# Edge sort of a graph network: counting, record copies and the first part's places arranged over three engines

### What does this kernel compute?

```python
edge_index = jnp.stack([src, dst])
x = x + _L0_gnn_ref(_layernorm(x, axis=-1), edge_weight, src, dst)   # segment_sum(values[:, None] * x[col], row)
x = x + _L0_ffn_ref(_layernorm(x, axis=-1)[None], ...)[0]             # experts
x = x + _L1_gnn_ref(_layernorm(x, axis=-1), edge_index, ...)         # attention over the same edges, summed by src
x = x + _L1_ffn_ref(_layernorm(x, axis=-1)[None], ...)[0]             # LSTM over 6250 nodes
```

### What was edited?

Of the 49 block counts VectorE makes the first 18, two in flight and written as bf16. ScalarE makes what the other 31 need: for each block boundary the sum of the signs of `hi - b + 0.5`, whose differences VectorE halves into counts. GpSimd writes the three columns of the edge records, and prepares constants. The places of the first part (60 columns) come from one running sum over a grid of 49 x 61 elements that is restarted at each block, a multiplication and a reduction over the blocks; the grid lies in `X`, so the load of `x` now waits until the first part is placed. The other six parts are placed as before.

```diff
--- before.py
+++ after.py
@@ -163,12 +163,19 @@
     START = [sum(ITS[:c]) for c in range(PARTS)]
     W = max(ITS) * SU
     ROOT_AT = 5
+    DB = 18
+    C0 = ITS[0] * SU
     src = sb("src_i", [P, EC], I32)
     hi_i = sb("hi_i", [P, EC], I32)
     hi = sb("hi", [P, EC])
     dst = sb("dst_i", [P, EC], I32)
     ew = sb("ew_in", [P, EC])
-    in_all = sb("in_all", [P, EC])
+    in_all = sb("in_all", [P, 2, EC], BF16)
+    signs = sb("signs", [P, EC], BF16)
+    above = sb("above", [P, NB + 1])
+    split = sb("split_at", [P, NB])
+    grid = [g["X"][:, :, :].rearrange("p b d -> p (b d)")[:, k * NB * (C0 + 1):(k + 1) * NB * (C0 + 1)] for k in range(3)]
+    keep, seen, order = (t.rearrange("p (b c) -> p b c", b=NB) for t in grid)
     in_b = sb("in_b", [P, W + REST], I32)
     rank = sb("rank", [P, W + REST])
     pos = sb("pos", [P, W + REST])
@@ -196,6 +203,7 @@
         "edges_loaded", "x_loaded", "records_cleared", "sort_consts", "sort_step", "bucket_counted", "bucket_summed", "item_step", "s_bw", "edges_placed",
         "scatter_staged", "ln0_step", "ln0_rooted", "y_stored"))
     pads = g["started"]
+    signed, hi_made, recorded, gridded = sem("bucket_signed"), sem("hi_made"), sem("records_made"), sem("first_places")
     with nc.Block() as block:
         @block.sync
         def _(sp):
@@ -219,10 +227,22 @@
             pool.wait_ge(ready, 3)
             pool.affine_select(out=upper[:, :], in_=upper[:, :], compare_op=ALU.is_gt, fill=0.0, base=0,
                                pattern=[[1, P]], channel_multiplier=-1).then_inc(ready, 1)
+            pool.iota(split[:, :], [[1, NB]], base=0, channel_multiplier=0, allow_small_or_imprecise_dtypes=True).then_inc(ready, 1)
+            pool.wait_ge(ready, 5)
+            nc.gpsimd.tensor_scalar(split[:, :], split[:, :], -1.0, 0.5, ALU.mult, ALU.add).then_inc(ready, 1)
+            pool.memset(above[:, NB:NB + 1], -float(EC)).then_inc(ready, 1)
+            pool.memset(grid[0], 1.0).then_inc(ready, 1)
+            pool.wait_ge(ready, 8)
+            pool.memset(keep[:, :, 0], 0.0).then_inc(ready, 1)
             pool.memset(zero[:, :], 0.0).then_inc(cleared, 1)
             pool.wait_ge(cleared, 1)
             for k in range(WAYS):
                 pool.dma_start(g["rec"][k].rearrange("(p r) f -> p (r f)", p=P), zero[:, :]).then_inc(g["scattered"][k], 16)
+            pool.wait_ge(loaded, 96)
+            pool.wait_ge(hi_made, 1)
+            nc.gpsimd.tensor_scalar(g["REC"][:, :, 0], src[:, :], 1.0, None, ALU.add).then_inc(recorded, 1)
+            nc.gpsimd.tensor_copy(g["REC"][:, :, 1], dst[:, :]).then_inc(recorded, 1)
+            nc.gpsimd.tensor_copy(g["REC"][:, :, 2], ew[:, :]).then_inc(recorded, 1)
             with pool.Fori(0, FULL) as i:
                 for u in range(SU):
                     h, k, turn = u // SH, u % WAYS, u // WAYS
@@ -245,8 +265,8 @@
 
         @block.tensor
         def _(pe):
-            pe.wait_ge(ready, 4)
-            pe.wait_ge(counted, NB)
+            pe.wait_ge(ready, 9)
+            pe.wait_ge(counted, DB + 2)
             nc.tensor.matmul(counts_ps[:, 0:NB], upper[:, :], cnt[:, :], start=True, stop=True)
             nc.tensor.matmul(g["ps"][1][:, 0:NB], ones[:, :], cnt[:, :], start=True, stop=True).then_inc(summed, 1)
 
@@ -263,6 +283,13 @@
                         act.wait_ge(g["scattered"][k], t * (16 * per) + (it - 1) * (16 * per) + 16 * (1 + (h + 1) * per // 2))
                     stage_half(t + it, h)
 
+            act.wait_ge(ready, 9)
+            act.wait_ge(hi_made, 2)
+            for b in range(DB, NB):
+                if b > DB:
+                    act.wait_ge(signed, b - DB)
+                nc.scalar.activation(signs[:, :], hi[:, :], ACT.Sign, bias=split[:, b:b + 1], accum_out=above[:, b:b + 1]).then_inc(signed, 1)
+            act.wait_ge(recorded, 3)
             for c in range(PARTS):
                 act.wait_ge(placed, c + 1)
                 if c == 0:
@@ -292,19 +319,23 @@
             link(vec.memset(dst[ER:P, EF:EC], 0))
             link(vec.memset(ew[ER:P, EF:EC], 0.0))
             link(vec.memset(pos[:, :], 0.0))
-            vec.memset(g["X"][:, NB - 1:NB + 1, :], 0.0).then_inc(pads, 1)
             dve.wait_ge(loaded, 96)
-            link(vec.tensor_single_scalar(hi_i[:, :], src[:, :], 7, ALU.arith_shift_right))
-            link(vec.tensor_copy(hi[:, :], hi_i[:, :]))
-            dve.wait_ge(ready, 4)
-            with dve.Fori(0, NB) as b:
-                vec.tensor_scalar(in_all[:, :], hi[:, :], item[:, ds(b, 1)], 0.0, ALU.is_equal, ALU.add,
-                                  accum_out=cnt[:, ds(b, 1)]).then_inc(counted, 1)
-                dve.wait_ge(counted, b + 1)
-
-            link(vec.tensor_scalar(g["REC"][:, :, 0], src[:, :], 1.0, None, ALU.add))
-            link(vec.tensor_copy(g["REC"][:, :, 1], dst[:, :]))
-            link(vec.tensor_copy(g["REC"][:, :, 2], ew[:, :]))
+            vec.tensor_single_scalar(hi_i[:, :], src[:, :], 7, ALU.arith_shift_right).then_inc(hi_made, 1)
+            dve.wait_ge(hi_made, 1)
+            vec.tensor_copy(hi[:, :], hi_i[:, :]).then_inc(hi_made, 1)
+            dve.wait_ge(hi_made, 2)
+            dve.wait_ge(ready, 9)
+            for b in range(DB):
+                if b >= 2:
+                    dve.wait_ge(counted, b - 1)
+                vec.tensor_scalar(in_all[:, b % 2, :], hi[:, :], item[:, b:b + 1], 0.0, ALU.is_equal, ALU.add,
+                                  accum_out=cnt[:, b:b + 1]).then_inc(counted, 1)
+            vec.tensor_tensor(seen[:, :, 1:C0 + 1], hi[:, 0:C0].rearrange("p (b c) -> p b c", b=1).to_broadcast([P, NB, C0]),
+                              item[:, 0:NB].rearrange("p (b c) -> p b c", c=1).to_broadcast([P, NB, C0]), ALU.is_equal).then_inc(gridded, 1)
+            dve.wait_ge(signed, NB - DB)
+            vec.tensor_tensor(cnt[:, DB:NB], above[:, DB:NB], above[:, DB + 1:NB + 1], ALU.subtract).then_inc(counted, 1)
+            dve.wait_ge(counted, DB + 1)
+            vec.tensor_scalar(cnt[:, DB:NB], cnt[:, DB:NB], 0.5, None, ALU.mult).then_inc(counted, 1)
             dve.wait_ge(summed, 1)
             link(vec.tensor_copy(tot[:, :], g["ps"][1][:, 0:NB]))
             link(vec.tensor_scalar(tot_i[:, :], tot[:, :], float(2 * P - 1), None, ALU.add))
@@ -315,8 +346,28 @@
             link(vec.tensor_scalar(first[:, :], first[:, :], float(P), -1.0, ALU.mult, ALU.add))
             link(vec.tensor_tensor(off[:, :], first[:, :], counts_ps[:, 0:NB], ALU.add))
 
+            def finish_place(c, a, w):
+                link(vec.tensor_copy(pos_i[:, 0:w], pos[:, 0:w]))
+                link(vec.tensor_single_scalar(col_i[:, 0:w], pos_i[:, 0:w], 7, ALU.arith_shift_right))
+                link(vec.tensor_single_scalar(pos_i[:, 0:w], pos_i[:, 0:w], P - 1, ALU.bitwise_and))
+                vec.scalar_tensor_tensor(out=g["POS"][:, a:a + w], in0=pos_i[:, 0:w], scalar=float(NI), in1=col_i[:, 0:w],
+                                         op0=ALU.mult, op1=ALU.add).then_inc(placed, 1)
+                dve.wait_ge(placed, c + 1)
+
+            vec.tensor_copy(seen[:, :, 0], off[:, :]).then_inc(gridded, 1)
+            dve.wait_ge(gridded, 2)
+            vec.tensor_tensor_scan(grid[2], grid[0], grid[1], 0.0, ALU.mult, ALU.add).then_inc(gridded, 1)
+            dve.wait_ge(gridded, 3)
+            vec.tensor_copy(off[:, :], order[:, :, C0]).then_inc(gridded, 1)
+            vec.tensor_tensor(keep[:, :, 1:C0 + 1], order[:, :, 1:C0 + 1], seen[:, :, 1:C0 + 1], ALU.mult).then_inc(gridded, 1)
+            dve.wait_ge(gridded, 5)
+            vec.tensor_reduce(pos[:, 0:C0], keep[:, :, 1:C0 + 1].rearrange("p b c -> p c b"), AX.X, ALU.add).then_inc(gridded, 1)
+            dve.wait_ge(gridded, 6)
+            finish_place(0, 0, C0)
+            vec.memset(g["X"][:, NB - 1:NB + 1, :], 0.0).then_inc(pads, 1)
+
             def place(c, a, w):
-                base = c * NB * 4
+                base = (c - 1) * NB * 4
                 with dve.Fori(0, NB) as b:
                     vec.tensor_single_scalar(in_b[:, 0:w], hi[:, a:a + w], item[:, ds(b, 1)], ALU.is_equal).then_inc(s_item, 1)
                     dve.wait_ge(s_item, b * 4 + (base + 1))
@@ -326,14 +377,9 @@
                     vec.tensor_copy(off[:, ds(b, 1)], rank[:, w - 1:w]).then_inc(s_item, 1)
                     vec.copy_predicated(pos[:, 0:w], in_b[:, 0:w], rank[:, 0:w]).then_inc(s_item, 1)
                     dve.wait_ge(s_item, b * 4 + (base + 4))
-                link(vec.tensor_copy(pos_i[:, 0:w], pos[:, 0:w]))
-                link(vec.tensor_single_scalar(col_i[:, 0:w], pos_i[:, 0:w], 7, ALU.arith_shift_right))
-                link(vec.tensor_single_scalar(pos_i[:, 0:w], pos_i[:, 0:w], P - 1, ALU.bitwise_and))
-                vec.scalar_tensor_tensor(out=g["POS"][:, a:a + w], in0=pos_i[:, 0:w], scalar=float(NI), in1=col_i[:, 0:w],
-                                         op0=ALU.mult, op1=ALU.add).then_inc(placed, 1)
```

(6 more changed lines are left out.)

### What does the profiler show before the change?

One profiled execution on the slowest core, in us unless ns is written; L12 is line 12 of the kernel. 1 busy time (PEld: TensorE's weight loads), 2 busy tenths in 40 slices (PEclk: granted clock), 3 DMA queues, 4 the chain that ended last, 5 costly groups with the idle time before them and its releaser, 6 DMA issues. The chain is left out here.

```text
span 23141.9 us, 1177012 instructions
## 1 busy us (share of the span) xinstructions
PE 18698.2 (81%) x481492; PEld 14253.0 (62%) x481597; DVE 11630.1 (50%) x42071; ACT 8321.5 (36%) x40155; POOL 7751.8 (33%) x12838
## 2 busy tenths in 40 slices
PE   0000555578888777899999999999999999999998
PEld 0000333353334666588888888888888888888886
DVE  6600333347776555555555555555555555555555
ACT  0000000028885111144444444444444444444443
POOL 4776777517777777300000000000000000000000
PEclk9999777789999888899999999999999999999999
DMA  1001333300001333300000000000000000000000
GB/s 38 1 1 34 100 105 105 72 13 2 2 2 40 99 99 99 90 2 2 2 2 2 2 2 2 2 2 2 2 2 2 2 2 2 2 2 2 2 2 13
DMA packets 371799, 554.40 MB, mean 24 GB/s; under 512 B 178954, under 2 KB 256174, under 8 KB 370350
## 3 DMA queue, kind: packets, MB, share of 16 engines
q0 software_dynamic: 263728, 455.21, 7.6%
q1 hardware_dynamic: 108030, 98.71, 1.3%
HBM read 493.23 MB, written 60.22 MB: 24 GB/s over the span
## 5 line engine op out<-in xcount | busy, mean ns | idle before, releaser
L1315 PE MATMUL banks<-ls_xp,ls_sel 128*128 128x64 f32 x37500 | 5512.4, 283 | 73.4 <-DVE ls_w L1382 10.4
L1302 POOL TENSOR_TENSOR ls_d<-ls_tf,ls_cell 128x2 f32<-128x2 f32 x6250 | 1233.9, 197 | 12029.8 <-ACT ls_tf L1346 12029.8
L1315 PEld LDWEIGHTS banks<-ls_xp,ls_sel 128*128 128x128 f32 x37500 | 4657.7, 191 | 844.0 <-issue 188.8
L1330 PE MATMUL banks<-ls_w,ls_ht 128*2 128x64 f32 x200000 | 3933.3, 219 | 0.0
L472 PE MATMUL banks<-ag_rows,ag_pick 128*128 128x256 f32 x3328 | 1208.4, 527 | 3113.9 <-DMA ag_rows<-y_table,ag_idx 3088.9
L1388 DVE STREAM_TRANSPOSE ls_f_cols<-banks 128x64 f32<-128x64 f32 x6250 | 1559.1, 249 | 3355.8 <-PE banks L1324 3355.8
L1346 ACT ACTIVATE ls_tf<-ls_f_cols 128x2 f32<-128x2 f32 x6250 | 1281.3, 205 | 5279.7 <-DVE ls_f_cols L1388 5279.7
L1330 PEld LDWEIGHTS banks<-ls_w,ls_ht 128*2 128x2 f32 x200000 | 3095.4, 85 | 0.0
L472 PEld LDWEIGHTS banks<-ag_rows,ag_pick 128*128 128x128 f32 x3328 | 832.7, 262 | 3489.0 <-DMA ag_rows<-y_table,ag_idx 2486.8
L1335 PE MATMUL banks<-ls_w,ls_ht 128*2 128x64 f32 x100000 | 2536.2, 219 | 0.0
L1324 PE MATMUL banks<-ls_w,ls_ht 128*1 128x64 f32 x100000 | 2522.0, 218 | 0.0
(11 more groups left out here) (292 smaller groups left out, 20587.1 us busy)
## 6 DMA issues: line engine op xcount, KB each, us to landing
ag_rows<-y_table,ag_idx POOLq DMA_INDIRECT x1664
mx_rows<-alpha_dst_table,mx_idx POOLq DMA_INDIRECT x1664
at_rows<-wh_table,at_idx POOLq DMA_INDIRECT x1664
projections<-xp_out SPq DMA_DIRECT2D x49, 512.0 KB, 2.6
rec_table<-st_rec,st_idx POOLq DMA_INDIRECT x1563, 2.1
ls_xp<-projections SPq DMA_DIRECT2D x1250, 20.0 KB
rec_table<-zero POOLq DMA_DIRECT2D x5, 2496.0 KB, 23.0
rec_part<-rec_table SPq DMA_DIRECT2D x5, 2496.0 KB, 20.4
```

Of the source, the lines that this page charges most:

```text
L1315: x = nc.tensor.matmul(bank[:, 0:HD], sel[:, u, :], xp[:, b, lo:lo + HD], start=True, stop=False)
L1330: m = nc.tensor.matmul(banks_ig[s][32 * j:32 * j + 2, 0:HD], ht[:, v, c, 1 - r:3 - r], w[:, c, j, lo:lo + HD], start=False, stop=(r, c) == ...
```

### How fast was the old version?

| | before |
|---|---|
| median of three runs | 23155.67 us |
| span of the profiled execution (the profile has no other time of it) | 23141.9 us |
| mean granted TensorE clock | 0.954 |
| TensorE busy | 18698.2 us (81%) |
| VectorE busy | 11630.1 us (50%) |
| ScalarE busy | 8321.5 us (36%) |
| GpSimd busy | 7751.8 us (33%) |

### Faster or slower?

The kernel now needs 0.59% less time.

| | before | after |
|---|---|---|
| median of four runs | 23154.07 us | 23016.74 us (23008.32 to 23029.98) |
| ratio, 95% interval | | 0.9941, 0.9928 to 0.9954 |
| span of the profiled execution | 23141.9 us | 23006.6 us |
| mean granted TensorE clock | 0.954 | 0.954 |
| first / last start of the scatter's main loop | 211.5 / 2264.4 us | 91.2 / 2144.5 us |

The change made the kernel 137 us faster by the medians and 135 us by the two profiled executions.

A forecast was written before the change was run, and what follows sets the result against it. GpSimd's gapless stream of indirect DMAs was taken to set the end, so its earlier start counts: 23156 - 118 + 2 = 23040 us, with 23000 to 23080 us in 8 cases of 10.

The forecast's parts named there:

- The stream's start: First indirect DMA of GpSimd's scatter: at about 94 us instead of 211.5, 118 us sooner.
- ScalarE's 31 passes: Block counts on ScalarE: about 1.8 us a pass, 56 us in all, from 16 to about 72 us.
- VectorE's 18: Block counts left on VectorE: 18 of 1.84 us, ending near 50 us.
- Halving, matmuls and offsets: Work between the counts and the first part's placing: about 5 us added.
- The scan over 2989 elements: Running sum that places the first part: at most 2.7 ns an element, 8 us.
- the multiplication: Step on the grid in placing the first part: 1.4 ns each for 2940 elements, 4 us.
- The reduction: Reduction in placing the first part: 1.4 ns each for 2940 elements, 4 us.
- The end of the part: Last work on the first part before the first DMA: about 1 us.
- The load of x beside the first scatters: Load of x during the scatter's start: can delay some scatters, charged 2 us.
- The placing of the later parts: Placing the parts after the first: keeps its distance to the scatter stream, since both move by the same amount.
- follows in order: Everything after GpSimd's DMA stream: follows it in order, so the earlier first DMA is what counts, 118 us.
- The strongest rival: LSTM stretch one per cent slower through another granted clock: gives back 144 us, time 23184 us; slower overall given 0.03.

The follow-up runs named there:

- counting side of the change alone: Changed kernel with the first part placed block by block and x loaded at the start, as before; counts split and records on GpSimd kept: 23093.26 us, ratio 0.9965.
- placing side alone: Changed kernel with all 49 counts and the record copies back on VectorE; scan over the grid and late load of x kept: 23093.72 us, ratio 0.997.

### Why the prediction came out where it did

The main cause: the scatter's stream of 1560 indirect DMAs on GpSimd, 2053 us long, bounds the sort, and the change let it begin 120.3 us sooner (91.2 instead of 211.5 us). Its last DMA went out 119.9 us sooner, and the program ended 135 us sooner by the profile, 137 us by the medians. With 116 us of needless VectorE passes put before the offsets of the changed kernel, the time went back to 23139 us against 23155 us of the kernel before, and the interval of their ratio includes no difference. With the counting side of the change alone the stream began 55 us sooner and the median fell by 62 us, with the placing side alone 58 us sooner and 61 us. So the head start is the gain, and it passes to the end about one to one.

Point by point:

- The stream's start was forecast at 94 us, it was 91.2. The forecast was that ScalarE's 31 passes, not VectorE's 18, end the counts, at 72 us. They did, at 69.5: 1.72 us a pass, forecast 1.8. VectorE was done with its counts at 46.5 us, forecast 50. Halving, matmuls and offsets took 3.6 us where 5 were given.
- The scan over 2989 elements took 6.4 us under a bound of 8, the multiplication 3.2 of 4. The reduction was under-sized, 5.8 us where 4 was given: it took 1.96 ns an element, the multiplication over as many elements 1.09. It reads the grid across, with 61 elements between two neighbours. The Trainium skill, in "SBUF — State Buffer" under "Specifications (TRN2)", says that the cachelines have 16 bytes and that each cross to a new line pays a penalty; a step of 61 f32 elements crosses into a new one at every element. The trace agrees with it in direction, but no run here reduced the same elements in a row, so this is not shown apart from the price of a reduction as such. The end of the part was given 1 us and took 2.3, from the end of the reduction at 88.9 us to the first DMA. That the sum came within 3 us of the measured start is in part luck: terms that were 6 us too large together stand against these two, 3 us too small.
- The load of x beside the first scatters was charged 2 us. It delayed one DMA by 0.8 us and three by 0.1 to 0.2 us, and the stream's wait for the second part swallowed most of it (7.56 down to 6.51 us). With the late load of x put alone into the kernel before, the last DMA of the scatter went out at 2261.8 us, not after 2264.4.
- The placing of the later parts was forecast to keep its distance to the stream. It did: no other wait for staged places appeared, and the stream's length changed by 0.4 us.
- The fall to 23017 us instead of 23040 holds about 2 us from the earlier start, 2 us from the charge for x and 2 us because the kernel before measured 23154 and not 23156 us. The step that missed is that everything after the scatter "follows in order", with its length unchanged: in the first pair of profiles the work after the scatter took 20862 us instead of 20878, 15 us less. The LSTM loop took 21 us less, 13234 us instead of 13255, and the second gather loop 6 us more (the LSTM is shorter than the "over 14,000 us" of the prediction, and one per cent of it is 133 us, not 144).
- The strongest rival was that the LSTM runs one per cent slower through another granted clock. It had the right stretch, and a part of the cause, but the sign was the other one and the size far smaller. The loop's first 20 us ran at a granted clock of 0.50 before the change and 0.92 after it, which is worth 7 of the 21 us; later the clock is 1.00 in both. In the other 14 us the turn of the loop is longer in the kernel before, with the same instructions: TensorE waits about once a turn, 0.28 instead of 0.24 us, for a cause that the profile does not show.
- In eight traces of six programs the LSTM loop takes 13230 to 13236 us where the scan over the grid is in the program and 13250 to 13264 us where it isn't, and held back by 116 us the changed kernel kept its short loop. So the difference goes with the program in these traces and not with the time at which it runs; but four of the six programs were profiled once only, and the kernel before went from the short turn to the long one within each of its two executions, about 1500 us into the loop.
- How much of this reaches the end is less clear. The changed kernel profiled again had the short loop too, but the whole of the work after the scatter took 20882 us, 4 us more than before the change, since the three gather loops together took 32 us longer. One kernel run against itself gave medians 12 us apart. The medians of the changed kernel (twice), of it held back and of its two halves alone show a gain of 3 to 17 us beyond the head start. All five lie on one side, but each is near or within this noise, so it is not shown that the short loop reaches the end.
- What makes the loop's turn dearer is open. It is not the late load of x, not the head start and not the new semaphores (the version with the counting side alone has them and the long loop). A cost that is fixed by the program alone doesn't explain the change within one execution. Whether the placement of the code has a part in it was not tried.

### What carries over to other kernels?

Where one engine's stream of transfers bounds a stage, look at what stands before its first transfer: here two blocks of VectorE work, of 117 and 79 us, of which about 60 us each could be taken off, and each microsecond taken off came off the end, as far as the spread of the medians lets it be seen. A loop of short dependent instructions is worth replacing by one long instruction even when that does more arithmetic: 49 rounds over 60 columns had 47 us of busy time and cost 77 us, the grid of 49 x 61 elements 19 us busy, of which 3 are hidden. And a difference of 15 us at the far end of a 23 ms program should be compared with a repeated profile of the same kernel before it is given a cause.

### What did the runs show of the hardware?

- A loop of unchanged instructions can cost differently in two programs, and even within one execution. TensorE's wait for issue per turn of the LSTM loop was 0.24 or 0.28 us, and in the kernel before it rose from one to the other 1480 us into the loop, and 1650 us into it in a second execution, at a granted clock of 1.00; VectorE's rounds of placing started 1.56 us apart in the kernel before and 1.65 us apart with the counting side alone, with equal busy times (12.4, 16.8 and 10.7 us over 49 rounds for compare, scan and predicated copy in both).
- The granted clock at the start of one and the same loop can differ. In five of eight traces TensorE had 0.50 or 0.51 (1.2 GHz) over the first 20 us of the LSTM loop, in three 0.91 or 0.92. In the 20 us ahead of it TensorE's matmuls were busy for 9.6 us in the kernel before, which had the slow start, and for 9.8 us in the changed kernel, which had the fast one; what decides between them is not shown. The slow start cost about 7 us.
- A running sum over f32 costs VectorE twice a plain two-input operation: 6.38 us for 2989 elements (2.1 ns each) against 3.21 us for 2940 (1.1 ns each). The Trainium skill, in "DVE: opcode table, instruction layouts, handler registers and perf-mode slots", section "Datapath and trigger behaviour", says that the built-in `tensor_tensor_scan` runs at half throughput. The trace agrees.
- The record copies, 1563 elements written three apart, took GpSimd 2.35 us each where VectorE took 1.21, and the conversion with an addition 5.00 us where VectorE took 1.22. GpSimd made them while VectorE counted, and no run has them alone. Groups of the kernel before, then of the changed kernel:

```profile
L305 DVE TENSOR_SCALAR records<-src_i 128x1563 f32<-128x1563 int32 x1 | 1.2, 1215 | 0.2 <-DVE in_all L301 0.2
...
L307 DVE COPY records<-ew_in 128x1563 f32<-128x1563 f32 x1 | 1.2, 1214 | 0.0
```

```profile
L243 POOL TENSOR_SCALAR records<-src_i 128x1563 f32<-128x1563 int32 x1 | 5.0, 5001 | 0.0
...
L245 POOL COPY records<-ew_in 128x1563 f32<-128x1563 f32 x1 | 2.4, 2352 | 0.0
```

They run beside the counts and cost nothing here.
- ScalarE's sum of a pass comes with its own read: 1.60 us for the pass over 1563 elements and 0.19 us for the accumulator, which overlap by 0.1 us, 1.72 us from pass to pass.
